# A selective-scan stage: input statistics of six units taken ahead of the scan, the gate split over ScalarE and GpSimd

## The chip, the cores and the metric

The kernel runs on one core of a Trainium2 chip. The metric is the device time of one execution in microseconds (us). The program has five stages one after the other; the change touches only the first, a selective state-space layer ("mamba") with the residual and the layer norm behind it. In the text PE is TensorE, DVE is VectorE, ACT is ScalarE, POOL is GpSimd and SP is the engine that issues most transfers.

## The reference, cut to the first stage

```
x = _layernorm(x + _L0_attn_ref(x, ...), axis=-1)        # x: 16 sequences x 256 steps x 128

# _L0_attn_ref, with 256 channels and 16 states for each:
xn    = (x - mu) * rsqrt(var + 1e-05) * norm_w + norm_b
xz    = xn @ in_proj_w;  x_b, z = xz[..., :256], xz[..., 256:]
x_b   = silu(causal_conv4(x_b, conv_w) + conv_b)
x_dbl = x_b @ x_proj_w                                    # delta_in, B_mat, C_mat
delta = softplus(delta_in @ dt_proj_w + dt_proj_b)
dA    = exp(delta[..., None] * -exp(A_log))
dBx   = (delta * x_b)[..., None] * B_mat[:, :, None, :]
h_t   = dA_t * h_(t-1) + dBx_t;   y_t = einsum('bdn,bn->bd', h_t, C_t)
y     = (y + x_b * D_param) * silu(z)                     # the gate
return y @ out_proj_w + residual
```

## The kernel before

`mamba_stage` works in eight units of two sequences (512 columns). Time lies along the free dimension, and the 256 channels are two halves j of 128 partitions. The 16 states are taken two at a time, so a unit has 16 slots: for each half j, eight pairs of states. Every engine runs the same list of slots S (unit u, place `at` = 0 to 15) in program order, and semaphores tie the engines together. One slot does this:

- ACT: `decay` makes dA for the slot two ahead (two Exp).
- PE: `spread` writes the B rows for the slot two ahead into one of three PSUM tiles `dBx`; then `add_up` adds the products of the slot two behind into the PSUM tile `yps`, which collects y over the eight slots of a half.
- DVE: `times_b` multiplies the next slot's `dBx` by `du`, then `scan` runs the recurrence over the present slot (128x1024).
- POOL: `times_c` multiplies the scan's result `h` by the C rows into `g` (128x1024).

Four buffers of dA, h and g let ACT run ahead and POOL lag. Between slots lie the steps that prepare unit u+1 and finish unit u-1:

- Preparing: input statistics on DVE (`stats_of` behind slot 13, two units ahead), `inverse_std` on POOL (slot 14), `normalise` on ACT (slot 15), then on PE `turn` (slot 0), `project_x` (slots 1 to 4), `project_z` (5, 6), `project_bc` (8) and `project_delta` (9, 11). They share one PSUM tile `wk`, which ACT empties each time (`take_x`, `take_z`, `silu`, `take_bc`, `soft`, `log`). POOL does `split` before its slot 10, `small` and `delta` before slots 11, 2 and 3, and `delta_x` before slots 12 and 4.
- Finishing: the gate, y times silu(z), is one DVE multiplication that reads `yps` from PSUM: for half 0 behind scan 9, for half 1 behind scan 1 of the next unit. `out` on PE stands in slot 13, `residual` on DVE behind scan 14, the output statistics behind scan 15, `inverse_std` for them on POOL behind slot 1.

An engine that waits at one step holds back everything behind it in its list: on PE, an `add_up` that waits for g holds back the next slot's `spread`, and in slot 13 `out`. `add_up` of a new half also waits until `yps` has been read.

Of the kernel before, what the change touches and what calls it, by code (L numbers as in the profile page):

```python
# [12 lines left out]
P = 128  # L13
# [157 lines left out]
def mamba_stage(nc, x_in, x_out, w):  # L171
# [15 lines left out]
    with Stage(nc, "mb") as s:  # L187
# [23 lines left out]
        rstd = s.sb("rstd", [P, NT])  # L211
        shift = s.sb("shift", [P, NT])
        xz = [s.sb(f"xz{k}", [P, 2 * H, N]) for k in range(2)]
        dl = [s.sb(f"dl{j}", [P, UB, T]) for j in range(H)]
# [9 lines left out]
        h = [s.sb(f"h{k}", [P, 2, N]) for k in range(R)]  # L224
        g = [s.sb(f"g{k}", [P, 2, N]) for k in range(R)]
        yg = [s.sb(f"yg{k}", [P, H, N]) for k in range(2)]
        r = s.sb("r", [P, NT, D])
# [10 lines left out]
        x_ld = [s.sem(f"x_ld{k}") for k in range(XR)]  # L238
        c_st, st = s.sem("c_st"), s.sem("st")
        c_ld = [s.sem(f"c_ld{i}") for i in range(Q)]  # L240
        B_done, dA_done, dBx_done, h_done = s.sem("B_done"), s.sem("dA_done"), s.sem("dBx_done"), s.sem("h_done")
        g_done, y_done = s.sem("g_done"), s.sem("y_done")
        var_done, xn_done, in_own, out_own = s.sem("var_done"), s.sem("xn_done"), s.sem("in_own"), s.sem("out_own")
# [7 lines left out]
        shift_done, oshift_done = s.sem("shift_done"), s.sem("oshift_done")  # L251
        ovar_done, xo_done, dve_own = s.sem("ovar_done"), s.sem("xo_done"), s.sem("dve_own")
        block = s.block()

# [26 lines left out]
        def unit(u):  # L281
            return 0 <= u < U

        @block.sync
        def _(sp):
# [3 lines left out]
            for k in range(1, XR):  # L289
                sp.dma_start(xt[k][:], x_in[k]).then_inc(x_ld[k], 16)  # L290

            def store_c(v):
# [26 lines left out]
        def _(pe):  # L319
# [20 lines left out]
            def add_up(S):  # L340

                u, j, i = parts(S)
                if i == 0:
                    if S == 0:
                        pe.wait_ge(setup, 3)
                    ahead(pe, gate_done, H * u + j)
                    pe.matmul(yps[:], skip[:, j, :], xz[u % 2][:, j, :], start=True, stop=False)
                pe.wait_ge(g_done, S + 1)
                for e in range(2):
                    m = pe.matmul(yps[:], ident[:], g[S % R][:, e, :], start=False, stop=(i == Q - 1 and e == 1))  # L350
                m.then_inc(y_done, 1)
# [82 lines left out]
        def _(sc):  # L434
# [73 lines left out]
            def normalise(src, rstd, shift, out, done):  # L508
                for t in range(NT):
                    a = A(out[:, t, :], src[:, t, :], ACT.Identity, bias=shift[:, t:t + 1], scale=rstd[:, t:t + 1])  # L510
                a.then_inc(done, 1)

            for S, u, at in slots():
                if running(S + 2):
                    decay(S + 2)
                if unit(u - 2) and at == 3:
                    sc.wait_ge(oshift_done, u - 1)
                    ahead(sc, st, 16 * (u - 2))
                    normalise(r, orstd, oshift, xo, xo_done)
                if unit(u + 2) and at == 15:  # L520
                    sc.wait_ge(shift_done, u + 3)
                    ahead(sc, xnT_mm, u + 2)
                    normalise(xt[(u + 2) % XR], rstd, shift, xn, xn_done)
                if unit(u + 1):
# [25 lines left out]
        def _(dve):  # L550
# [40 lines left out]

            def gate(u, j):
                dve.wait_ge(y_done, u * SL + Q * (j + 1))
                ahead(dve, out_mm, u - 1)
                V.tensor_tensor(yg[u % 2][:, j, :], yps[:], xz[u % 2][:, H + j, :], ALU.mult).then_inc(gate_done, 1)

            def residual(w_):
# [13 lines left out]
            for S, u, at in slots():  # L611
                if running(S + 1):
                    times_b(S + 1)
                if running(S):
                    scan(S)
                if unit(u) and at == 9:
                    gate(u, 0)
                if unit(u - 1):
                    if at == 1:
                        gate(u - 1, 1)  # L620
                    if at == 14:
                        residual(u - 1)
                    if at == 15:
                        dve.wait_ge(r_done, u)
                        stats_of(r, ostats, omv, ovar_done)
                if unit(u + 2) and at == 13:
                    v = u + 2
# [9 lines left out]
        def _(pool):  # L637
# [3 lines left out]
            def inverse_std(mv, rstd, shift, own, n, done):  # L641
                G.tensor_scalar(rstd[:], mv[:, :, 1], EPS, None, ALU.add).then_inc(own, 1)
                pool.wait_ge(own, 3 * n + 1)
                G.tensor_tensor(rstd[:], rstd[:], half_neg[:].broadcast_to([P, NT]), ALU.pow).then_inc(own, 1)
                pool.wait_ge(own, 3 * n + 2)
# [12 lines left out]
            def split(v):  # L658
                b = bc[v % 2]
                pool.wait_ge(shift_done, v + 1)  # L660
                ahead(pool, g_done, (v - 1) * SL + 10)
# [23 lines left out]
            def delta_x(v, j):  # L685
# [3 lines left out]
                                ALU.mult).then_inc(du_done, 1)  # L689

            for S, u, at in slots():
                if unit(u + 1):
                    if at == 10:
# [13 lines left out]
                if running(S):  # L707
                    times_c(S)
                if unit(u + 2) and at == 14:
                    pool.wait_ge(var_done, u + 3)  # L710
                    ahead(pool, xn_done, u + 2)
                    inverse_std(mv, rstd, shift, in_own, u + 2, shift_done)
                if unit(u - 2) and at == 1:
                    pool.wait_ge(ovar_done, u - 1)
                    ahead(pool, xo_done, u - 2)
                    inverse_std(omv, orstd, oshift, out_own, u - 2, oshift_done)

# [2129 lines left out]
```

## Time and profile before

| | |
|---|---|
| time, median of 3 runs | 1588.74 us (1585.91 to 1589.31) |
| time of the profiled execution | 1581.66 us |
| its span from first to last instruction | 1579.7 us |
| granted TensorE clock over the span | 0.878 |
| busy over the whole span | PE 77%, DVE 68%, POOL 59%, ACT 57% |
| first stage | from 0 to about 542 us |
| one unit of it in the steady part | 58.4 to 60.2 us |

Busy shares of the whole span mix five stages with different limits; what the change is worth is read from the first 542 us. In the rows further down a line shows the start and the duration of an instruction, its engine and source line, and in brackets how long the engine had stood idle before it and what ended the idle time.

### The profile page before, as it was taken

The page shows a single profiled execution, that of the slowest core. Times are in us where ns is not written, and L with a number is a line of the kernel's source. Part 1 is how long each engine was busy: PE and PEld are TensorE (multiplying, and loading weights), DVE is VectorE, ACT ScalarE, POOL GpSimd, SP SyncE. Part 2 cuts the span into 40 slices and gives each one's busy share as a digit, 9 for nine tenths or more (in the row PEclk, how much of TensorE's full clock was granted, in tenths as well). Part 3 has the DMA queues.
Part 4 walks back from the last instruction along what each step waited for, and adds up shares of the span by engine and source line. Part 5 has one row for each costly group of instructions (what it writes and reads, how often), then busy time and mean ns, then how long its engine had stood idle before and what let it go on. Part 6 is the DMA issues. An engine that isn't in the chain of part 4 may idle for free. (4 is left out here: it accounts for less than half of the span.)

```text
span 1579.7 us, 22671 instructions
## 1 busy us (share of the span) xinstructions
PE 1216.5 (77%) x7378; PEld 695.5 (44%) x7378; DVE 1068.9 (68%) x2024; ACT 906.2 (57%) x1510; POOL 939.2 (59%) x1011
## 2 busy tenths in 40 slices
PE   4789889889887589999834776289999998456652
PEld 2234434434442335666632776145555554334421
DVE  1699999999989445667642565266767665258862
ACT  3686686687684146555502665046666667256663
POOL 1688998998988303444427245476666661146664
PEclk9699999999999899999967999589999999655555
DMA  4121231231220200000072300100000000100000
GB/s 140 63 94 41 94 108 45 90 103 48 86 94 20 84 16 7 11 10 11 1 219 71 82 26 24 40 11 12 15 16 15 12 9 10 40 14 21 14 14 20
DMA packets 60450, 73.11 MB, mean 46 GB/s; under 512 B 7216, under 2 KB 48880, under 8 KB 59952
## 3 DMA queue, kind: packets, MB, share of 16 engines
q1 hardware_dynamic: 56880, 65.03, 13.0%
q0 software_dynamic: 2304, 4.79, 0.8%
q10 hardware_dynamic: 1152, 1.85, 0.3%
q8 instruction: 61, 1.00, 0.3%
q14 instruction: 53, 0.43, 0.1%
HBM read 57.62 MB, written 14.04 MB: 45 GB/s over the span
## 5 line engine op out<-in xcount | busy, mean ns | idle before, releaser
L656 POOL TENSOR_TENSOR mb_g<-mb_h,mb_crep 128x1024 f32<-128x1024 f32 x128 | 300.4, 2361 | 57.5 <-DVE mb_h L587 48.7
L587 DVE TENSOR_TENSOR_SCAN mb_h<-mb_dA,mb_dBx 128x1024 f32<-128x1024 f32 x128 | 291.5, 2277 | 9.2 <-issue 8.6
L350 PE MATMUL mb_yps<-mb_g,mb_ident 128*128 128x512 f32 x512 | 250.0, 612 | 28.2 <-POOL mb_g L656 28.2
L580 DVE TENSOR_TENSOR mb_dBx<-mb_du,mb_dBx 128x1024 f32<-128x1024 f32 x128 | 155.0, 1211 | 40.9 <-POOL mb_du L688 31.5
L460 ACT ACTIVATE mb_dA<-mb_dl,mb_a_neg 128x510 f32<-128x510 f32 x256 | 166.4, 710 | 24.1 <-DVE mb_h L587 23.9
L2001 DVE TENSOR_REDUCE sa_mx<-sa_mps 128x3 f32<-128x384 f32 x256 | 130.5, 552 | 55.0 <-PE sa_mps L1811 52.6
L1928 ACT ACTIVATE sa_p<-sa_sps 128x384 f32<-128x384 f32 x256 | 112.2, 493 | 94.8 <-PE sa_sps L1827 93.1
L350 PEld LDWEIGHTS mb_yps<-mb_g,mb_ident 128*128 128x128 f32 x512 | 97.4, 194 | 122.7 <-issue 69.7
L1060 POOL TENSOR_TENSOR xa_e<-xa_e,xa_rc 128x1024 f32<-128x1024 f32 x32 | 60.9, 1902 | 135.0 <-DVE xa_rc L1021 135.0
L337 PE MATMUL mb_dBx<-mb_bc,mb_sel 128*128 128x512 bf16 x256 | 79.2, 393 | 11.2 <-DVE mb_h L587 11.0
L1018 DVE TENSOR_REDUCE xa_sm<-xa_e 128x16 f32<-128x1024 f32 x32 | 39.0, 1220 | 63.3 <-ACT xa_e L962 63.3
L2657 POOL TENSOR_SCALAR tl_hq<-tl_hr 128x512 bf16<-128x512 f32 x32 | 61.5, 1921 | 18.2 <-ACT tl_hr L2426 16.2
L855 PE MATMUL xa_sps<-xa_kall,xa_xT 128*128 128x512 f32 x128 | 64.8, 631 | 7.1 <-ACT xa_xT L939 7.1
L370 PE MATMUL mb_wk<-mb_xnT,mb_w_tap 128*128 128x512 f32 x128 | 63.8, 625 | 1.8 <-ACT mb_xz L472 0.9
L890 PE MATMUL xa_ops<-xa_vp,xa_pT 128*128 128x128 f32 x512 | 62.4, 276 | 1.7 <-ACT xa_pT L957 1.1
L337 PEld LDWEIGHTS mb_dBx<-mb_bc,mb_sel 128*128 128x128 bf16 x256 | 23.9, 100 | 84.0 <-issue 52.8
L890 PEld LDWEIGHTS xa_ops<-xa_vp,xa_pT 128*128 128x128 f32 x512 | 59.6, 192 | 2.1 <-ACT xa_pT L957 1.3
L2347 PE MATMUL tl_tps<-tl_identb,tl_hq 128*128 128x128 bf16 x128 | 16.6, 311 | 56.4 <-POOL tl_hq L2657 56.4
L957 ACT ACTIVATE xa_pT<-xa_tp 128x1024 f32<-128x1024 f32 x32 | 32.7, 1023 | 42.7 <-PE xa_tp L869 42.7
L1425 PE MATMUL ff_hps<-ff_xsT,ff_w1t 128*128 128x128 f32 x320 | 44.6, 286 | 14.6 <-DVE ff_hb L1578 14.6
L472 ACT ACTIVATE mb_xz<-mb_wk,mb_conv_b 128x512 f32<-128x512 f32 x16 | 11.0, 687 | 74.0 <-PE mb_wk L370 74.0
L1811 PE MATMUL sa_mps<-sa_mask_q,sa_identb 128*128 128x256 bf16 x256 | 51.6, 284 | 0.0
(407 smaller groups left out, 2994.2 us busy)
## 6 DMA issues: line engine op xcount, KB each, us to landing
mb_crep<-mb_c_rows SPq DMA_DIRECT2D x64, 512.0 KB, 3.9
ff_w<-ff_w_w SPq DMA_DIRECT2D x2, 2048.0 KB, 10.6
x_sorted<-ff_xs SPq DMA_DIRECT2D x1, 2640.0 KB, 12.6
ff_xs<-x_sorted SPq DMA_DIRECT2D x10, 264.0 KB, 5.1
mb_xt<-x SPq DMA_DIRECT2D x8, 256.0 KB, 4.1
x<-mb_xo SPq DMA_DIRECT2D x8, 256.0 KB, 2.3
xa_xt<-x SPq DMA_DIRECT2D x16, 128.0 KB, 2.1
sa_xt<-x SPq DMA_DIRECT2D x16, 128.0 KB, 2.1
```

The lines of the kernel that those rows point to most:

```text
L337: m = pe.matmul(dBx[S % RP][:, e, :], sel[:, 2 * i + e, :], bc[u % 2][:], start=True, stop=True)
L350: m = pe.matmul(yps[:], ident[:], g[S % R][:, e, :], start=False, stop=(i == Q - 1 and e == 1))
L370: m = pe.matmul(wk[:], w_tap[:, c, j * P:(j + 1) * P], xnT[:, :, c:c + T], start=(c == 0), stop=(c == DC - 1))
L460: a = A(dA[S % R][:, e, :, 1:], dl[j][:, :, 1:], ACT.Exp, scale=a_neg[:, j, 2 * i + e:2 * i + e + 1])
L580: V.tensor_tensor(dBx[S % RP][:], du[j][:].unsqueeze(1).broadcast_to([P, 2, N]), dBx[S % RP][:], ALU.mult).then_inc(dBx_done, 1)
L587: V.tensor_tensor_scan(h[S % R][:].rearrange("p e n -> p (e n)"), dA[S % R][:].rearrange("p e b t -> p (e b t)"), dBx[S % RP][:].rearrange ...
L656: G.tensor_tensor(g[S % R][:], h[S % R][:], crep[:, 2 * i:2 * i + 2, :], ALU.mult).then_inc(g_done, 1)
L855: m = pe.matmul(sps[q][:, c, :], xT[u % 2][:, q * P:(q + 1) * P], kall[:, u, 8 * c:8 * c + 8, :], start=True, stop=True)
L890: m = pe.matmul(ops[:, q * D:(q + 1) * D], pT[i % PR][:, a, :], vp[u % VR][:, a, :], start=(a == 0), stop=(a == PAIRS - 1))
L1928: A(p[q % 2][:, h % 4, :], sps[h % 2][:, 0:3 * P], ACT.Exp).then_inc(exp_done, 1)
L2001: V.tensor_reduce(mx[:, h, :], mps[(NH * u + h) % MR][:, 0:3 * P].rearrange("p (b k) -> p b k", k=P), axis=AX.X, op=ALU.max).then_inc(max_ ...
L2657: G.tensor_scalar(hq[k][:, t, :], hr[k][:, t, :], ROUND, 127.0, ALU.subtract, ALU.min).then_inc(hq_done, 1)
```

## The change

Three things are different. The input statistics and the inverse standard deviations of units 2 to 7 are computed once, before the first scan; six more transfers bring these inputs into the `h` buffers, which are unused then, and the steps behind slots 13 (DVE) and 14 (POOL) are gone for those units. The gate is divided: ACT copies the finished `yps` into a new SBUF tile `yc` (`take_y`), and POOL multiplies `yc` by silu(z) before `split` in slot 10 and before `small` in slot 2. PE's next half waits for the copy (`y_taken`) instead of the gate.

```diff
+        rest = [h[k // 2][:, k % 2, :].rearrange("p (t d) -> p t d", d=D) for k in range(REST)]
...
+            for k in range(REST):
+                sp.dma_start(rest[k], x_in[k + 2]).then_inc(rest_ld, 16)
...
-                    ahead(pe, gate_done, H * u + j)
+                    ahead(pe, y_taken, H * u + j)
...
+            def take_y(u, j):
+                sc.wait_ge(y_done, u * SL + Q * (j + 1))
+                ahead(sc, gate_done, H * (u - 1) + j + 1)
+                A(yc[j][:], yps[:], ACT.Copy).then_inc(y_taken, 1)
...
+                if unit(u) and at == 9:
+                    take_y(u, 0)
+                if unit(u - 1) and at == 1:
+                    take_y(u - 1, 1)
...
-            def gate(u, j):
-                dve.wait_ge(y_done, u * SL + Q * (j + 1))
-                ahead(dve, out_mm, u - 1)
-                V.tensor_tensor(yg[u % 2][:, j, :], yps[:], xz[u % 2][:, H + j, :], ALU.mult).then_inc(gate_done, 1)
...
+                if u == -1 and at == 14:
+                    dve.wait_ge(rest_ld, 16 * REST)
+                    for k in range(REST):
+                        for t in range(NT):
+                            i = V.bn_stats(stats_r[:, k * NT + t, :], rest[k][:, t, :])
+                    then(i)
+                    for t in range(REST * NT):
+                        i = V.bn_aggr(mv_r[:, t, :], stats_r[:, t, :])
+                    i.then_inc(var_done, 1)
-                if unit(u + 2) and at == 13:
+                if u < 0 and unit(u + 2) and at == 13:
...
+            def gate(u, j):
+                pool.wait_ge(y_taken, H * u + j + 1)
+                ahead(pool, out_mm, u - 1)
+                G.tensor_tensor(yg[u % 2][:, j, :], yc[j][:], xz[u % 2][:, H + j, :], ALU.mult).then_inc(gate_done, 1)
+                pool.wait_ge(gate_done, H * u + j + 1)
...
+                if unit(u) and at == 10:
+                    gate(u, 0)
+                if unit(u - 1) and at == 2:
+                    gate(u - 1, 1)
...
-                if unit(u + 2) and at == 14:
+                if u < 0 and unit(u + 2) and at == 14:
...
+                if u == -1 and at == 15:
+                    pool.wait_ge(var_done, 3)
+                    inverse_std(mv_r, rstd_r, shift_r, in_own, 2, shift_done)
```

First place, POOL around slot 10 of unit 1 (the first row holds `times_c` of slots 4 to 9, then comes `split` in three rows, `times_c` of slot 10, and `small`). Before:

```order
L656 TENSOR_TENSOR mb_g<-mb_h,mb_crep 128x1024 x6
L664 TENSOR_TENSOR mb_bcf<-mb_bcf,mb_bc 64x512
L666 CAST mb_bc<-mb_bcf 64x512
L668 TENSOR_TENSOR mb_bc<-mb_bcf,mb_bc 32x512
L656 TENSOR_TENSOR mb_g<-mb_h,mb_crep 128x1024
L675 TENSOR_TENSOR mb_sp_v<-mb_sp_t,mb_sp_v 128x512
```

Now:

```order
L681 TENSOR_TENSOR mb_g<-mb_h,mb_crep 128x1024 x6
L719 TENSOR_TENSOR mb_yg<-mb_yc,mb_xz 128x512
L689 TENSOR_TENSOR mb_bcf<-mb_bcf,mb_bc 64x512
L691 CAST mb_bc<-mb_bcf 64x512
L693 TENSOR_TENSOR mb_bc<-mb_bcf,mb_bc 32x512
L681 TENSOR_TENSOR mb_g<-mb_h,mb_crep 128x1024
L700 TENSOR_TENSOR mb_sp_v<-mb_sp_t,mb_sp_v 128x512
```

The gate of half 0 (L719) now stands ahead of `split`, and everything behind it on POOL moves back by one instruction.

Second place, POOL from slot 1 to slot 3 in unit 2, behind `times_c` of slot 1 (first row; the four small rows are `inverse_std` of the output statistics). Before:

```order
L656 TENSOR_TENSOR mb_g<-mb_h,mb_crep 128x1024 x3
L642 TENSOR_SCALAR mb_orstd<-mb_omv 128x4
L644 TENSOR_TENSOR mb_orstd<-mb_orstd,mb_half_neg 128x4
L646 TENSOR_TENSOR mb_oshift<-mb_omv,mb_orstd 128x4
L648 TENSOR_SCALAR mb_oshift<-mb_oshift 128x4
L675 TENSOR_TENSOR mb_sp_v<-mb_sp_t,mb_sp_v 128x512
L677 TENSOR_TENSOR mb_sp_v<-mb_sp_v,mb_sp_l 128x512
```

Now:

```order
L681 TENSOR_TENSOR mb_g<-mb_h,mb_crep 128x1024 x6
L667 TENSOR_SCALAR mb_orstd<-mb_omv 128x4
L669 TENSOR_TENSOR mb_orstd<-mb_orstd,mb_half_neg 128x4
L671 TENSOR_TENSOR mb_oshift<-mb_omv,mb_orstd 128x4
L673 TENSOR_SCALAR mb_oshift<-mb_oshift 128x4
L719 TENSOR_TENSOR mb_yg<-mb_yc,mb_xz 128x512
L700 TENSOR_TENSOR mb_sp_v<-mb_sp_t,mb_sp_v 128x512
L702 TENSOR_TENSOR mb_sp_v<-mb_sp_v,mb_sp_l 128x512
```

The gate of half 1 stands between `inverse_std` and `small`; the row of `times_c` is longer because the four rows of the input statistics that stood inside it are gone.

Third place, DVE from scan 13 to `residual` behind scan 14 in unit 1. Before:

```order
L587 SCALAR_TENSOR_TENSOR mb_h<-mb_dA,mb_dBx 128x1024
L605 BN_STATS mb_stats<-mb_xt 128x6 x4
L608 BN_AGGR mb_mv<-mb_stats 128x2 x4
L580 TENSOR_TENSOR mb_dBx<-mb_du,mb_dBx 128x1024
L587 SCALAR_TENSOR_TENSOR mb_h<-mb_dA,mb_dBx 128x1024
L600 SCALAR_TENSOR_TENSOR mb_r<-mb_xt,mb_wk 128x512
```

Now:

```order
L612 SCALAR_TENSOR_TENSOR mb_h<-mb_dA,mb_dBx 128x1024
L605 TENSOR_TENSOR mb_dBx<-mb_du,mb_dBx 128x1024
L612 SCALAR_TENSOR_TENSOR mb_h<-mb_dA,mb_dBx 128x1024
L620 SCALAR_TENSOR_TENSOR mb_r<-mb_xt,mb_wk 128x512
L605 TENSOR_TENSOR mb_dBx<-mb_du,mb_dBx 128x1024
```

The eight small instructions of the input statistics are gone from the slots of units 0 to 5, and `residual` comes that much sooner in DVE's list.

## Rows read from the trace of the kernel before

**Rows 1.** One steady unit: length, busy us (instructions) of PE, PEld, DVE, ACT, POOL; clock, DMA.

```profile
149.20:208.09 58.89, 53.27 (x153) 24.23 (x154) 57.24 (x52) 44.53 (x68) 53.59 (x35) 1.00 0.24 81
```

**Rows 2.** Waits of DVE from 90 to 480 us: total, times, longest.

```profile
DVE mb_r L600 <- PE mb_wk L381: 7.5, 3, 4.1
```

**Rows 3.** Timeline of unit 1, slots 9 to 14, POOL, PE and DVE.

```profile
149.36 2.35 POOL L656 TENSOR_TENSOR mb_g<-mb_h,mb_crep 128x1024 f32<-128x1024 f32 x1 [2.13 <-DVE mb_h L587]
157.51 1.27 POOL L675 TENSOR_TENSOR mb_sp_v<-mb_sp_t,mb_sp_v 128x512 f32<-128x512 f32 x1
161.43 2.36 POOL L656 TENSOR_TENSOR mb_g<-mb_h,mb_crep 128x1024 f32<-128x1024 f32 x1
163.84 1.98 PE L350 MATMUL mb_yps<-mb_g,mb_ident 128*128 128x512 f32 x4 [3.26 <-POOL mb_g L656]
165.66 1.95 PE L381 MATMUL mb_wk<-mb_w_out,mb_yg 128*128 128x128 f32 x16
165.32 2.27 DVE L587 TENSOR_TENSOR_SCAN mb_h<-mb_dA,mb_dBx 128x1024 f32<-128x1024 f32 x1
167.65 0.69 DVE L600 SCALAR_TENSOR_TENSOR mb_r<-mb_xt,mb_wk 128x512 f32<-128x512 f32 x1
```

**Rows 4.** Timeline of unit 6, DVE at `residual`.

```profile
467.10 0.69 DVE L600 SCALAR_TENSOR_TENSOR mb_r<-mb_xt,mb_wk 128x512 f32<-128x512 f32 x1 [4.13 <-PE mb_wk L381]
```

**Rows 5.** Timeline of unit 2, slots 1 to 9.

```profile
179.59 2.36 POOL L656 TENSOR_TENSOR mb_g<-mb_h,mb_crep 128x1024 f32<-128x1024 f32 x1 [0.93 <-issue]
186.52 2.36 POOL L656 TENSOR_TENSOR mb_g<-mb_h,mb_crep 128x1024 f32<-128x1024 f32 x1
189.12 1.88 PE L350 MATMUL mb_yps<-mb_g,mb_ident 128*128 128x512 f32 x4
198.88 0.60 ACT L477 ACTIVATE mb_xz<-mb_wk 128x512 f32<-128x512 f32 x1 [1.30 <-PE mb_wk L389]
205.89 2.29 DVE L587 TENSOR_TENSOR_SCAN mb_h<-mb_dA,mb_dBx 128x1024 f32<-128x1024 f32 x1 [1.54 <-issue]
```

**Rows 6.** Timeline of unit 3, PE's weight load for `add_up` of slot 2.

```profile
247.96 0.30 PEld L350 LDWEIGHTS mb_yps<-mb_g,mb_ident 128*128 128x128 f32 x2 [0.46 <-POOL mb_g L656]
```

**Rows 7.** Prices: DVE's gate and what follows it, a POOL multiplication, ACT's copies.

```profile
179.37 0.67 DVE L595 TENSOR_TENSOR mb_yg<-mb_yps,mb_xz 128x512 f32<-128x512 f32 x1
179.95 1.22 DVE L580 TENSOR_TENSOR mb_dBx<-mb_du,mb_dBx 128x1024 f32<-128x1024 f32 x1
158.86 1.27 POOL L677 TENSOR_TENSOR mb_sp_v<-mb_sp_v,mb_sp_l 128x512 f32<-128x512 f32 x1
L477 ACT ACTIVATE mb_xz<-mb_wk 128x512 f32<-128x512 f32 x14 | 8.3, 594 | 14.4 <-PE mb_wk L389 14.4
```

**Rows 8.** Timeline of unit 1, DVE's input statistics and what follows them.

```profile
163.03 0.84 DVE L605 BATCH_NORM_STATS2 mb_stats<-mb_xt 128x6 f32<-128x128 f32 x4
164.21 1.21 DVE L580 TENSOR_TENSOR mb_dBx<-mb_du,mb_dBx 128x1024 f32<-128x1024 f32 x1
```

**Rows 9.** Timeline of the start, DVE and POOL.

```profile
46.30 1.23 DVE L580 TENSOR_TENSOR mb_dBx<-mb_du,mb_dBx 128x1024 f32<-128x1024 f32 x1 [31.54 <-POOL mb_du L688]
46.67 1.05 POOL L644 TENSOR_TENSOR mb_rstd<-mb_rstd,mb_half_neg 128x4 f32<-128x4 f32 x1
54.33 2.35 POOL L656 TENSOR_TENSOR mb_g<-mb_h,mb_crep 128x1024 f32<-128x1024 f32 x1 [6.00 <-DVE mb_h L587]
```

**Rows 10.** PE's wait at `turn` in unit 2; in unit 1 the second gate, then `spread` of slot 2.

```profile
175.75 0.66 PE L359 MATMUL mb_wk<-mb_ident,mb_xn 128*128 128x128 f32 x4 [1.69 <-ACT mb_xn L510]
120.17 0.69 DVE L595 TENSOR_TENSOR mb_yg<-mb_yps,mb_xz 128x512 f32<-128x512 f32 x1
121.68 0.59 PE L337 MATMUL mb_dBx<-mb_bc,mb_sel 128*128 128x512 bf16 x2
```

**Rows 11.** Unit 3, slots 13 and 14: PE's busy us (instructions), clock, DMA; then DVE's `residual`.

```profile
281.40:287.00 5.60, 5.59 (x22) 0.70 0.45 162
286.90 0.69 DVE L600 SCALAR_TENSOR_TENSOR mb_r<-mb_xt,mb_wk 128x512 f32<-128x512 f32 x1 [1.72 <-PE mb_wk L381]
```

More of the change, by code:

```diff
@@ L212, in mamba_stage @@
         shift = s.sb("shift", [P, NT])
+        REST = U - 2
+        stats_r = s.sb("stats_r", [P, REST * NT, 6])
+        mv_r = s.sb("mv_r", [P, REST * NT, 2])
+        rstd_r = s.sb("rstd_r", [P, REST * NT])
+        shift_r = s.sb("shift_r", [P, REST * NT])
         xz = [s.sb(f"xz{k}", [P, 2 * H, N]) for k in range(2)]
@@ L225, in mamba_stage @@
         g = [s.sb(f"g{k}", [P, 2, N]) for k in range(R)]
+        yc = [s.sb(f"yc{j}", [P, N]) for j in range(H)]
         yg = [s.sb(f"yg{k}", [P, H, N]) for k in range(2)]
@@ L238, in mamba_stage @@
         x_ld = [s.sem(f"x_ld{k}") for k in range(XR)]
-        c_st, st = s.sem("c_st"), s.sem("st")
+        c_st, st, rest_ld = s.sem("c_st"), s.sem("st"), s.sem("rest_ld")
         c_ld = [s.sem(f"c_ld{i}") for i in range(Q)]
         B_done, dA_done, dBx_done, h_done = s.sem("B_done"), s.sem("dA_done"), s.sem("dBx_done"), s.sem("h_done")
+        y_taken = s.sem("y_taken")
         g_done, y_done = s.sem("g_done"), s.sem("y_done")
@@ L520, in _ @@
                 if unit(u + 2) and at == 15:
-                    sc.wait_ge(shift_done, u + 3)
-                    ahead(sc, xnT_mm, u + 2)
-                    normalise(xt[(u + 2) % XR], rstd, shift, xn, xn_done)
+                    v = u + 2
+                    sc.wait_ge(shift_done, min(v, 2) + 1)
+                    ahead(sc, xnT_mm, v)
+                    if v < 2:
+                        normalise(xt[v % XR], rstd, shift, xn, xn_done)
+                    else:
+                        sc.wait_ge(x_ld[v % XR], 16 * (v // XR + 1))
+                        tiles = slice((v - 2) * NT, (v - 1) * NT)
+                        normalise(xt[v % XR], rstd_r[:, tiles], shift_r[:, tiles], xn, xn_done)
                 if unit(u + 1):
@@ L615, in _ @@
                     scan(S)
-                if unit(u) and at == 9:
-                    gate(u, 0)
                 if unit(u - 1):
-                    if at == 1:
-                        gate(u - 1, 1)
                     if at == 14:
@@ L643, in inverse_std @@
                 pool.wait_ge(own, 3 * n + 1)
-                G.tensor_tensor(rstd[:], rstd[:], half_neg[:].broadcast_to([P, NT]), ALU.pow).then_inc(own, 1)
+                G.tensor_tensor(rstd[:], rstd[:], half_neg[:].broadcast_to([P, rstd.shape[1]]), ALU.pow).then_inc(own, 1)
                 pool.wait_ge(own, 3 * n + 2)
@@ L659, in split @@
                 b = bc[v % 2]
-                pool.wait_ge(shift_done, v + 1)
+                pool.wait_ge(shift_done, min(v, 2) + 1)
                 ahead(pool, g_done, (v - 1) * SL + 10)
```

## The prediction

> **What bounds the kernel now.** I read the busy time by unit first, then who waits for whom, then the timeline of single units, because an average over a unit hides which wait ends last at each place. In a steady unit DVE is busy 57.24 of 58.89 us, PE 53.27 and POOL 53.59 [rows 1]. DVE looks like the limit, and the change takes work from it. But three engines within 4 us of each other, running lists in a fixed order, can take turns at setting the pace, so each stretch has to be followed by itself.
>
> Stretch A runs from scan 9 to `residual` behind scan 14. POOL has no backlog at its start: `times_c` of slot 9 begins at 149.36 after POOL waited 2.13 us for the scan [rows 3]. Then POOL works through `split`, slot 10, `small`, `delta` and slot 11, which ends at 161.43 + 2.36 = 163.79. PE has stood idle 3.26 us for exactly this and starts `add_up` at 163.84; `out` follows at 165.66 and ends at 165.66 + 1.95 = 167.61; `residual` starts on DVE at 167.65 [rows 3]. DVE's own work, scan 14, ended at 165.32 + 2.27 = 167.59 [rows 3]. So the chain POOL, PE, DVE and DVE's own list arrive within 0.06 us of each other. The reader is to see that DVE's full list is no proof here: shorten it, and it waits for POOL. Unit 6 shows that without any change. There are no input statistics left to take there, and DVE does not get ahead: it waits 4.13 us at `residual` [rows 4], more than half of the 7.5 us that it lost there in all from 90 to 480 us [rows 2].
>
> Stretch B, from `residual` to scan 1 of the next unit, is DVE's alone: POOL has caught up by the end of it, and waits 0.93 us before slot 1 [rows 5].
>
> Stretch C runs from scan 1 to scan 9. POOL does slot 1 at 179.59, `inverse_std`, `small`, and slot 2 from 186.52 to 188.88; PE takes that product at 189.12, 0.24 us later [rows 5]. In unit 3 PE even waits 0.46 us for it [rows 6]. From there PE goes on without a gap to `project_z`, ACT waits 1.30 us for that, takes z at 198.88, applies silu, and only then makes the decays for slot 9; scan 9 starts at 205.89 after DVE stood idle 1.54 us [rows 5]. POOL's list and PE's are level in this stretch, and DVE waits for them at its end.
>
> **The change part by part.** *DVE loses* 16 gates, each worth 179.95 - 179.37 = 0.58 us of its list [rows 7], and six sets of input statistics at 164.21 - 163.03 = 1.18 us [rows 8]. That is 9.3 + 7.1 = 16.4 us of DVE work. In stretch A it takes 0.58 + 1.18 us from a list that then arrives 1.8 us ahead of POOL and PE; in stretch C 0.58 us from one that already waits. I count nothing for it in the seven units 0 to 6, and 2 x 0.58 us in the last one, where no next unit is prepared, POOL keeps up and DVE has no wait.
>
> *POOL gains* a gate before `split` and one before `small`. A two-input 128x512 multiplication in a chain of dependent ones costs 158.86 - 157.51 = 1.35 us from start to start [rows 3, 7]; the shape is the same, so both bounds are this row. It stands ahead of the two chains just described.
> - Stretch A, units 0 to 6: the full 1.35 us, slack 0.06. 7 x 1.35 = 9.45 us.
> - Stretch C, units 2 to 6: between 1.35 - 0.24 = 1.11 and 1.35 us. I take 1.25, because unit 3 shows no slack: 5 x 1.25 = 6.25 us. Unit 0 has no such gate. In unit 1 no output statistics are due yet, and the missing `inverse_std`, of which the power alone is 1.05 us [rows 9], makes most of the room.
>
> *The inverse of the input statistics* leaves slot 14 of POOL. It was in a place where POOL catches up anyway, so POOL gains nothing there. But ACT no longer waits for it, and PE's wait of 1.69 us at `turn` [rows 10] goes. In units 2 to 6 POOL's chain is then the later one. In unit 1 PE started `spread` of slot 2 at 121.68, 1.51 us after scan 1 had made way for the gate at 120.17 [rows 10]; a gain between 0 and 1.51 us, I take 1.3, since that lateness runs through to scan 9.
>
> *ACT gains* two copies of 128x512 out of PSUM, 0.594 us each [rows 7]. At slot 9 ACT would otherwise wait for PE's `project_delta`, at slot 1 it runs ahead of DVE, so I count nothing; uncovered they would cost 0.6 us a place, about 8 us in all. PE's next half waits for the copy instead of the gate, at about the same time.
>
> *At the start* DVE waits 31.54 us for the first `du` [rows 9]. The 24 rows of statistics cost 6 x 1.18 = 7.1 us and fit, even if their six transfers land late; if that cover were gone they would cost those 7.1 us. POOL takes the power of 24 columns where it took 4 in 1.05 us: between 1.05 and 6 x 1.05 = 6.3 us, against 6.00 us of idle time before its first product [rows 9]. I take it as hidden; at the upper end it delays the first product by about 1 us.
>
> *At the end* nothing hides the last gate: copy plus POOL's product replace DVE's, 0.594 + 1.27 - 0.67 = 1.2 us more [rows 7], which cancels the 1.16 us gained in the last unit.
>
> *PE's clock.* PE's idle time ahead of slot 13's `add_up` grows from 3.26 us [rows 3] to about 4.3, part of the 1.35 us being spent one slot earlier. After that idle time the granted clock stayed at 1.00 in units 1, 2 and 4 and fell in units 0, 3, 5 and 6; in unit 3 it was 0.70 in slots 13 and 14 and `residual` came 1.72 us late [rows 11], so stretches of PE ran at 1.2 GHz instead of 2.4. Longer idle time can only make that more frequent. I let it fall in two of the three units that were spared: 2 x 1.7 = 3.4 us. The bounds are 0 and, if every unit lost what unit 6 lost beyond its missing statistics (4.13 - 1.18 = 2.95 us [rows 4, 8]), three times 2.95 and two times 1.2, that is 11.2 us.
>
> The sum: 9.45 + 6.25 - 1.3 + 3.4 + 0 = 17.8 us. The profiled execution took 1581.66 us with a span of 1579.7; it would take 1599.5. It lies 7.1 us under the median of 1588.74, and the stage does not explain that difference, so I add the sum to the median: 1606.5, given as 1606.
>
> Against this stands a reading by busy share. The row has DVE at 57.24 of 58.89 us [rows 1]. The Trainium skill, "Perfetto Trace Analysis", section "Identifying the Most-Contended Engine", says that the engine with the highest occupancy is the bottleneck and is to be optimised first; that is what the change does, and by it the 16.4 us would come off. The trace does not bear it out at the places where DVE has less to do (unit 6, above).
>
> **The rivals.**
> - *DVE sets the pace after all, and the kernel gets faster.* Its whole list shrinks: 16.4 us less, 1.2 us more at the end, so 1573.5. For it: DVE's busy share. Against: the 4.13 us wait in unit 6. It decides if POOL's two chains have more than 1.35 us to spare; they show 0.06 and at most 0.24. Chance 0.16.
> - *Only the gate in slot 10 counts*, because PE's recovered 1.69 us at `turn` loosens stretch C enough: 9.45 - 1.3 and 0 to 3.4 us for the clock, about 10 us more, 1598.7. Against: the product of slot 2 comes from POOL, however early PE is. Chance 0.11.
> - *The clock falls everywhere and stays down longer*: 17.8 - 3.4 + 11.2 = 25.6 us, 1614.3. Chance 0.10.
> - *Losses and gains cancel*: the gates cost POOL half of what the row says or DVE gains half of its list. Chance 0.08.
>
> **How the numbers follow.** My forecast, 11 to 22 us slower, has 0.55. About 0.2%, 3.2 us, is what a measurement of this kernel can tell from no change. Slower takes the forecast, the slot-10 case and the clock case: 0.55 + 0.11 + 0.10 = 0.76; same 0.08; faster 0.16. The range 1584 to 1620 leaves out most of the faster case and the far end of the clock case, together about 0.2. The likeliest case by itself spans 1600 to 1611.
>
> **What would show it.** In the profile of the changed kernel DVE should wait about 3 us for PE at `residual` in every unit from 1 to 6, and one to two us at `times_b` of slot 7 for `spread`; POOL's idle time per unit should stay at scan 9 and scan 1 and nowhere in slots 10 to 12; PE's wait before slot 13's `add_up` should be over 4 us; a unit should last 61 to 63 us; PE should no longer wait for ACT at `turn`. DVE idle before the first scan should shrink by about 7 us with the first scan no later. I am wrong if a unit lasts less than 58 us with DVE busy throughout, which would mean that POOL's lists have room that I did not see, or if ACT's copies show up as waits of PE or POOL.

## Result, and the profile after

The changed kernel takes 1601.7 us (median of 6 runs) against 1583.93 us for the kernel before (median of 6): ratio 1.0098, 95% interval 1.0070 to 1.0126, 17.8 us slower by the medians. Its profiled execution took 1606.14 us with a span of 1604.2. In it the first stage ends 19.2 us later than in the profile of before (561.41 instead of 542.18). The untouched stages behind it add another 5.2 us in this pair; the medians differ by 17.8 us in all, so I take these 5.2 us as scatter between runs, and the account below is that of the first stage.

One unit of the profile after, with the columns of [rows 1]:

```profile
145.52:208.85 63.33, 55.99 (x153) 25.28 (x152) 55.02 (x41) 45.23 (x70) 54.52 (x34) 0.95 0.23 76
```

DVE has 2.2 us less to do than in [rows 1], POOL 0.9 more, and the unit is 4.4 us longer. All waits of DVE from 90 to 500 us, to be held against [rows 2]; the last line is the one for `times_b` in the kernel before, from 90 to 480 us:

```profile
DVE mb_r L620 <- PE mb_wk L391: 29.8, 6, 5.6
DVE mb_dBx L605 <- PE mb_dBx L347: 11.9, 8, 2.4
DVE mb_h L612 <- issue: 8.5, 7, 1.3
...
DVE mb_dBx L580 <- PE mb_dBx L337: 1.4, 2, 1.0
```

`residual` waits in all six units, 5.0 us each, where before it waited 7.5 us in three; `times_b` waits for `spread` 11.9 us instead of 1.4. Stretch A of unit 2 in the timeline (scan 9, then POOL's list, then PE, then `residual`), which answers to [rows 3]:

```profile
208.85 2.29 DVE L612 TENSOR_TENSOR_SCAN mb_h<-mb_dA,mb_dBx 128x1024 f32<-128x1024 f32 x1 [1.26 <-issue]
...
211.22 2.36 POOL L681 TENSOR_TENSOR mb_g<-mb_h,mb_crep 128x1024 f32<-128x1024 f32 x1 [2.31 <-DVE mb_h L612]
213.55 1.26 POOL L719 TENSOR_TENSOR mb_yg<-mb_yc,mb_xz 128x512 f32<-128x512 f32 x1
214.89 1.16 POOL L689 TENSOR_TENSOR mb_bcf<-mb_bcf,mb_bc 64x512 f32<-64x512 f32 x1
...
224.28 2.35 POOL L681 TENSOR_TENSOR mb_g<-mb_h,mb_crep 128x1024 f32<-128x1024 f32 x1
...
226.69 3.56 PE L360 MATMUL mb_yps<-mb_g,mb_ident 128*128 128x512 f32 x4 [3.82 <-POOL mb_g L681]
230.08 1.95 PE L391 MATMUL mb_wk<-mb_w_out,mb_yg 128*128 128x128 f32 x16
...
232.07 0.69 DVE L620 SCALAR_TENSOR_TENSOR mb_r<-mb_xt,mb_wk 128x512 f32<-128x512 f32 x1 [4.39 <-PE mb_wk L391]
```

Two things hold `residual` back. From the product of slot 9 to that of slot 11 POOL takes 224.28 - 211.22 = 13.06 us instead of 161.43 - 149.36 = 12.07 [rows 3]. And PE, which waited 3.82 us, then does the four products of `add_up` in 3.56 us, where [rows 3] has 1.98. That is the granted clock, here for 12 us of PE from 10 us behind scan 9 on, in units 1 to 6 (busy us, clock, DMA):

```profile
155.52:167.52 12.00, 8.04 (x18) 0.75 0.25 88
218.85:230.85 12.00, 8.02 (x22) 0.86 0.27 88
281.28:293.28 12.00, 8.02 (x18) 0.78 0.25 87
344.89:356.89 12.00, 8.02 (x21) 0.86 0.27 88
407.44:419.44 12.00, 8.03 (x18) 0.78 0.26 87
471.10:483.10 12.00, 8.03 (x21) 0.86 0.25 87
```

A mean between 0.5 and 1.0 is a mixture of 1.2 and 2.4 GHz: the clock falls in every unit. Stretch C of unit 2, to be held against [rows 5]: the gate, the product of slot 2, PE's wait for it.

```profile
185.93 1.26 POOL L719 TENSOR_TENSOR mb_yg<-mb_yc,mb_xz 128x512 f32<-128x512 f32 x1
189.85 2.36 POOL L681 TENSOR_TENSOR mb_g<-mb_h,mb_crep 128x1024 f32<-128x1024 f32 x1
192.26 1.98 PE L360 MATMUL mb_yps<-mb_g,mb_ident 128*128 128x512 f32 x4 [1.01 <-POOL mb_g L681]
```

The start and the last unit (the second `times_b` row has its wait in the last unit, where none was expected):

```profile
45.73 1.23 DVE L605 TENSOR_TENSOR mb_dBx<-mb_du,mb_dBx 128x1024 f32<-128x1024 f32 x1 [19.22 <-POOL mb_du L713]
48.20 4.18 POOL L669 TENSOR_TENSOR mb_rstd_r<-mb_rstd_r,mb_half_neg 128x24 f32<-128x24 f32 x1
53.76 2.35 POOL L681 TENSOR_TENSOR mb_g<-mb_h,mb_crep 128x1024 f32<-128x1024 f32 x1 [0.68 <-DVE mb_h L612]
511.72 1.23 DVE L605 TENSOR_TENSOR mb_dBx<-mb_du,mb_dBx 128x1024 f32<-128x1024 f32 x1 [2.26 <-PE mb_dBx L347]
```

### The profile page after: what moved, and what is told of

It is laid out like the page before. It is cut to its first block and busy times, and to the rows that moved or that the text cites. A ratio compares the mean times of both kernels' runs of the same rounds, so it can differ in the third digit from the quotient of the medians.

```text
span 1604.2 us, 22684 instructions
## 1 busy us (share of the span) xinstructions
PE 1221.1 (76%) x7378; PEld 698.3 (44%) x7378; DVE 1058.8 (66%) x2008; ACT 914.6 (57%) x1526; POOL 953.9 (59%) x1007
## 5 line engine op out<-in xcount | busy, mean ns | idle before, releaser
L360 PE MATMUL mb_yps<-mb_g,mb_ident 128*128 128x512 f32 x512 | 257.6, 628 | 38.7 <-POOL mb_g L681 38.6
L605 DVE TENSOR_TENSOR mb_dBx<-mb_du,mb_dBx 128x1024 f32<-128x1024 f32 x128 | 154.9, 1210 | 40.9 <-PE mb_dBx L347 21.7
L470 ACT ACTIVATE mb_dA<-mb_dl,mb_a_neg 128x510 f32<-128x510 f32 x256 | 166.5, 710 | 15.0 <-DVE mb_h L612 11.3
L1671 POOL DMA_INDIRECT x_sorted<-ah_tokens,ff_slot x32 | 31.5, 986 | 38.1 <-DVE ff_ended L1588 28.8
```

The costliest lines, as they stand in the source:

```text
L470: a = A(dA[S % R][:, e, :, 1:], dl[j][:, :, 1:], ACT.Exp, scale=a_neg[:, j, 2 * i + e:2 * i + e + 1])
L605: V.tensor_tensor(dBx[S % RP][:], du[j][:].unsqueeze(1).broadcast_to([P, 2, N]), dBx[S % RP][:], ALU.mult).then_inc(dBx_done, 1)
```

## The experiments

Theory: the chain POOL, PE, `residual` was level with DVE's list, so the gates on POOL are paid in full and DVE's shorter list brings nothing; PE's clock, which falls behind its idle time, costs something on top. First rival: DVE sets the pace. Second rival: POOL is simply full.

Lengths in us from the timelines of the profiled runs: A is the start of `residual` minus the start of scan 9 (mean of units 1 to 6), B from there to scan 1, C from scan 1 to scan 9 (mean of units 2 to 6). Ratios are to the kernel before on the same chip.

| kernel | A | B | C | stage end | median | ratio (95%) |
|---|---|---|---|---|---|---|
| before | 21.7 | 9.5 | 28.5 | 542.2 | 1583.9 to 1589.1 | 1 |
| after | 23.8 | 9.5 | 29.7 | 561.4 | 1601.7 | 1.0098 (1.0070 to 1.0126) |
| statistics ahead only | 23.1 | 9.5 | 28.4 | 549.3 | 1589.6 | 1.0013 (0.9987 to 1.0039) |
| gate divided only | 23.9 | 9.5 | 29.7 | 563.8 | 1604.82 | 1.0126 (1.0099 to 1.0154) |
| copy on ACT, product on DVE | 23.6 | 9.5 | 28.4 | 552.0 | 1592.77 | 1.0035 (1.0009 to 1.0060) |
| POOL's gates in slots 14 and 6 | 23.3 | 9.5 | 31.0 | 563.9 | 1605.07 | 1.0109 (1.0082 to 1.0135) |
| after, extra products on PE | 21.6 | 9.5 | 29.7 | 547.9 | 1589.05 | 1.0019 (0.9997 to 1.0041) |
| before, extra products on PE | 20.6 | 9.5 | 28.5 | 536.8 | 1576.24 | 0.9934 (0.9909 to 0.9958) |
| before, slot 11 first | 20.3 | 9.7 | 28.6 | 535.1 | 1573.99 | 0.9923 (0.9892 to 0.9953) |
| everything moved | 22.7 | 9.8 | 28.2 | 549.3 | 1591.92 | 1.0041 (1.0025 to 1.0058) |
| statistics ahead, slot 11 first | 19.3 | 10.4 | 28.4 | 532.8 | 1576.27 | 0.9917 (0.9886 to 0.9948) |
| everything moved, output earlier | 20.0 | 11.1 | 28.2 | 541.6 | 1586.44 | 0.9978 (0.9953 to 1.0002) |
| after, slot 11 first | 18.8 | 11.3 | 29.7 | 543.5 | 1586.75 | 0.9978 (0.9955 to 1.0001) |

**The two halves of the change apart.** Statistics ahead, gate on DVE as before; and the gate divided, statistics in their old places. The cut shows the first of the two, with remarks behind #.

```diff
-                if unit(u) and at == 10:
-                    gate(u, 0)          # POOL; likewise take_y on ACT
+                if unit(u) and at == 9:
+                    gate(u, 0)          # DVE, from yps, as before
```

> The statistics are taken ahead as in the changed kernel, the gate stays on DVE as before. Theory (POOL's list sets the pace in the stretches scan 9 to residual and scan 1 to scan 9): DVE's 7.1 us less list only become waits at residual of about 1.2 us a unit; ratio to before between 0.997 and 1.002, 1579 to 1587 us. Rival 1 (DVE's list sets the pace): 7.1 us less, ratio 0.9955, 1577 us. Rival 2 (the six early transfers and the moved statistics are what makes the changed kernel slow): ratio near 1.010, 1600 us.

> The gate is divided as in the changed kernel, the statistics stay in slots 13 and 14 as before. Theory: about as slow as the changed kernel, ratio 1.009 to 1.013 (1598 to 1605 us), with waits at residual smaller by up to 1.2 us where DVE does its statistics meanwhile. Rival 1 (DVE's list): 9.3 us less and 1.2 us more at the end, ratio 0.995. Rival 2 (early transfers and statistics): ratio 1.00.

Taking 7.1 us off DVE's list gave no gain: the interval of the ratio holds 1, and the first rival's 0.9955 lies outside it. The waits of DVE (90 to 490 us), unit 3's PE, and PE's busy us, clock and DMA during its `add_up` in the kernel with the statistics alone moved show where it went:

```profile
DVE mb_r L621 <- PE mb_wk L391: 21.7, 6, 4.1
...
283.55 3.78 PE L360 MATMUL mb_yps<-mb_g,mb_ident 128*128 128x512 f32 x4 [3.26 <-POOL mb_g L686]
287.13 2.93 PE L391 MATMUL mb_wk<-mb_w_out,mb_yg 128*128 128x128 f32 x16
...
283.55:287.33 3.78, 3.78 (x5) 0.50 0.42 139
```

The wait at `residual` grew from 7.5 to 21.7 us, by twice what DVE saved. PE waits 3.26 us, exactly as in [rows 3], but here its clock is at 0.50 afterwards: from the start of `add_up` to the end of `out` it takes 290.06 - 283.55 = 6.51 us, where it took 167.61 - 163.84 = 3.77. So the wait of PE did not change, and the clock fell all the same. The division of the gate alone carries the whole loss; C lengthens by 1.2 us with it and not without it.

**Which half of the divided gate costs.** ACT copies, DVE multiplies the copy in slots 10 and 2; POOL has no gate. The cut is held against DVE's gate in the kernel before.

```diff
-                V.tensor_tensor(yg[u % 2][:, j, :], yps[:], xz[u % 2][:, H + j, :], ALU.mult)
+                V.tensor_tensor(yg[u % 2][:, j, :], yc[j][:], xz[u % 2][:, H + j, :], ALU.mult)
```

> Statistics ahead and the copy on ACT as in the changed kernel, but DVE multiplies the copy, in slots 10 and 2; only POOL's share of the gate is taken back. Theory: ratio 0.997 to 1.003, 1579 to 1589 us, DVE's gate at 0.6 to 0.7 us. Rival 3 (ACT's copies and PE's wait for them cost, 0.6 us a place and more): ratio 1.005 or more, 1592 us or more. The Trainium skill, 'SBUF — State Buffer', says that a DVE instruction with two SBUF inputs and a GpSimd instruction that reads SBUF exclude each other; by that DVE's gate, now with two SBUF inputs, could take up to a whole product of POOL longer, 2.4 us, mostly in places where DVE would wait anyway.

C is back at 28.4 us, so ACT's copies cost nothing there, and POOL's product is the price of C. What is left of the loss, 0.35%, just above the expected range, stands in A. There PE waits a little less than in [rows 3], and `add_up` takes 3.78 us in each of units 1 to 6 (here unit 3), where it took that long in four of them with the statistics alone moved:

```profile
285.92 3.78 PE L360 MATMUL mb_yps<-mb_g,mb_ident 128*128 128x512 f32 x4 [3.13 <-POOL mb_g L690]
```

Whether ACT's copies cost anything in A beside this is not shown.

**The gates later on POOL**, behind the two chains.

```diff
-                if unit(u) and at == 10:
+                if unit(u) and at == 14:
                     gate(u, 0)
-                if unit(u - 1) and at == 2:
+                if unit(u - 1) and at == 6:
                     gate(u - 1, 1)
```

> The changed kernel with POOL's two gates moved to places where POOL waits for scans: ahead of its slots 14 and 6 instead of 10 and 2. Same work on every engine. Theory: the gates leave the two chains, PE's wait ahead of slot 13's add_up falls back to about 3.3 us, ratio 0.997 to 1.003, 1579 to 1589 us. Rival 4 (POOL is short of time as a whole, so the gate costs its 1.35 us wherever it stands; or the copies on ACT cost): ratio near 1.010, 1600 us.

The forecast of no loss failed: C became longer, 31.0 us. In A the wait of PE ahead of slot 13 fell back to 3.3 us as expected, but the clock fell behind it in units 1 to 5, and A stayed at 23.3 us. The waits of ACT, then of PE, from 90 to 490 us:

```profile
ACT mb_xz L487 <- POOL mb_yg L719: 27.4, 6, 5.0
...
PE mb_yps L360 <- POOL mb_g L681: 22.8, 7, 3.3
PE mb_wk L399 <- ACT mb_xz L487: 11.1, 5, 2.2
```

`take_z` for the next unit overwrites the z that the late gate still reads. The gate has an earliest place (its sum) and a latest one (that buffer), and the second had not been looked for.

**The clock.** Four (in the kernel before: three) extra products of 128x512 into the empty `wk`, whose result nobody uses, stand ahead of `add_up` in slot 13, where PE would be idle.

```diff
+                if running(S - LAG) and at == 13 and unit(u + 1):
+                    pe.wait_ge(rel_done, H * (u + 1) + H)
+                    for t in range(4):
+                        pe.matmul(wk[:], ident[:], xz[u % 2][:, 0, :], start=True, stop=True)
```

> The changed kernel with four more matmuls on PE, into the PSUM tile that out overwrites, ahead of slot 13's add_up in units 0 to 6, where PE stands idle for 3.8 us; their results are not used. Theory with a clock term (half or more of what the change costs in scan 9 to residual is PE at half rate after the idle time): that stretch falls from 23.2 to 24.4 us to about 21.5, PE's clock stays at 1.00 there, and the time falls by 10 to 15 us, ratio to before 1.001 to 1.005. Rival (POOL's 1.35 us at each place are the whole cost): the stretch stays above 23 us and the ratio near 1.010.

> The kernel before with three such matmuls at the same place; results not used. Theory with a clock term: scan 9 to residual is 20.5 to 20.7 us in all units from 1 to 6, where it was 22.3, 22.3 and 23.6 in three of them, so 5 to 8 us less, ratio 0.995 to 0.997. Rival: unchanged, ratio 0.999 to 1.001.

Unit 2 of the changed kernel with them, PE and `residual`, then PE's busy us, clock and DMA from scan 9 to `residual`:

```profile
220.07 3.70 PE L427 MATMUL mb_wk<-mb_xz,mb_ident 128*128 128x512 f32 x8 [0.29 <-ACT mb_sp_r L509]
223.62 1.98 PE L360 MATMUL mb_yps<-mb_g,mb_ident 128*128 128x512 f32 x4
225.44 1.95 PE L391 MATMUL mb_wk<-mb_w_out,mb_yg 128*128 128x128 f32 x16
227.43 0.69 DVE L624 SCALAR_TENSOR_TENSOR mb_r<-mb_xt,mb_wk 128x512 f32<-128x512 f32 x1 [2.81 <-PE mb_wk L391]
...
205.79:227.43 21.64, 20.54 (x63) 1.00 0.32 99
```

More work on PE made both kernels faster: the idle time is filled, `add_up` takes 1.98 us, and A is 21.6 us in all six units of the changed kernel. The granted clock from scan 9 to `residual` is 1.00 in every one of these units of both kernels. With the clock out of the way the gate's own cost in A is 21.64 - 20.64 = 1.0 us. The kernel before gained more than expected. In its unit 6 with extra products, where no statistics are left on DVE, `residual` waits and A is 20.67 us, as in the units that have them:

```profile
461.24 0.69 DVE L604 SCALAR_TENSOR_TENSOR mb_r<-mb_xt,mb_wk 128x512 f32<-128x512 f32 x1 [1.25 <-PE mb_wk L381]
```

That is the level chain at full clock.

**The order on POOL.** If it is that chain, its product of slot 11 should go ahead of `small` and `delta` of half 0, which are needed only for the next unit.

```diff
                     if at == 11:
-                        small(u + 1, 0)
-                        delta(u + 1, 0)
                     if at == 12:
+                        small(u + 1, 0)
+                        delta(u + 1, 0)
                         delta_x(u + 1, 0)
```

> The kernel before with POOL's times_c of slot 11 ahead of small and delta of the next unit instead of behind them; same work. Theory (POOL's list up to slot 11 sets the time of residual): PE no longer waits ahead of slot 13, scan 9 to residual is DVE's own 20.5 us in all units, 5 to 8 us less, ratio 0.995 to 0.997; PE's wait moves to slot 14, behind out. Rival 1 (DVE's list sets the pace already): ratio 0.999 to 1.001. Rival 5 (the same work of POOL's is late one slot further on, and the clock falls there): ratio 1.000 or above.

In the kernel before this alone gives 0.9923. Unit 3, PE and DVE:

```profile
279.58 1.95 PE L381 MATMUL mb_wk<-mb_w_out,mb_yg 128*128 128x128 f32 x16
...
284.78 3.46 PE L350 MATMUL mb_yps<-mb_g,mb_ident 128*128 128x512 f32 x4 [2.81 <-POOL mb_g L656]
284.97 0.66 DVE L600 SCALAR_TENSOR_TENSOR mb_r<-mb_xt,mb_wk 128x512 f32<-128x512 f32 x1
```

`out` ends at 281.53, 3.4 us ahead of `residual`, which no longer waits. The clock still falls, but behind `out`: `add_up` of the next slot takes 3.46 us. A is 20.52 us in units 1 to 5, hardly less than the 20.6 us that the old order has at full clock, and the intervals of the two ratios overlap; so most of this gain is the clock's price taken off the path to `residual`, not time of POOL's. Now DVE's list does set A, and its work must count. The same order with the statistics ahead:

> Statistics ahead, gate left on DVE, and POOL's product of slot 11 ahead of small and delta of half 0. Theory (the chain POOL, PE, DVE is what holds stretch A once DVE's list is shorter, and the idle time of PE in it brings the clock down): without small and delta ahead of the product of slot 11 the chain is shorter, PE waits less, DVE's own list sets the stretch. It is the list of the last unit, 18.7 to 19.4 us, where the same statistics ahead alone gave 22.1 to 23.5; with 9.5 and 28.4 us for the other two stretches a unit lasts 56.6 to 57.3 us against 58.4 with the order changed alone; ratio to the kernel before 0.983 to 0.988. Rival (POOL or ACT hold the stretch at 20.5 us whatever DVE does): no gain over the order changed alone, ratio 0.991 or more.

A falls to 19.3 us in every unit, 1.18 us below the 20.52 of units 1 to 5 with the order alone: the price of the statistics in [rows 8]. But B grows by 0.9 us, and the ratio missed its forecast of 0.983 to 0.988. Unit 3 behind `residual`:

```profile
284.24 3.77 ACT L470 ACTIVATE mb_dA<-mb_dl,mb_a_neg 128x510 f32<-128x510 f32 x6
...
285.66 2.29 DVE L608 TENSOR_TENSOR_SCAN mb_h<-mb_dA,mb_dBx 128x1024 f32<-128x1024 f32 x1 [0.82 <-DVE mb_dBx L601]
```

Scan 15 waits 0.82 us although its `times_b` had ended. The first two of ACT's six decays are the ones for slot 15; ACT began them only 1.4 us earlier, without having stood idle, and by the trace's single records they end at 285.57, 0.09 us before the scan starts. So the wait is for ACT's list, the next one in the row. These two kernels, and the kernel before with extra products, beat the kernel before; their intervals overlap, so nothing is decided between them, and that the statistics' 1.18 us are worth anything in time is not shown.

**The gate on POOL with the new order.** First with everything moved (gate of half 0 in slot 14, output inverse in slot 8, output normalisation in slot 13), then with the normalisation in slot 7 and its inverse in slot 5, then the changed kernel with the new order and nothing else.

```diff
-                if unit(u - 2) and at == 3:
+                if unit(u - 2) and at == 13:
                     sc.wait_ge(oshift_done, u - 1)
```

> The changed kernel with four of POOL's steps moved off the two chains: times_c of slot 11 ahead of small and delta, the gate of half 0 ahead of slot 14, the inverse of the output statistics (with ACT's normalise and the store behind it) from slot 1 to slot 8, the gate of half 1 stays in slot 2. Same work on every engine. Theory: scan 9 to residual is DVE's own list, about 19 us, scan 1 to scan 9 is 28 to 28.4 us, 10 to 18 us less than before, ratio 0.989 to 0.994. Rival 4 (POOL is short of time as a whole, the gate costs its 1.35 us wherever it stands): ratio 1.005 or more.

> As the version with everything moved, but the output normalisation stands at slot 7 of ACT instead of slot 13 (its inverse at slot 5 of POOL, the store at slot 8). Theory: the wait of 4.7 us at the residual was for ACT's reading of r in that place, and nothing else; it goes, stretch A falls from 23.5 to about 18.8 us, stretches B and C stay at 9.5 to 11.0 and 28.2 to 28.7: a unit of 56.5 to 58.5 us, ratio 0.986 to 0.996. Rival (POOL, now full at 55 us a unit, or ACT, holds the stretch itself): stretch A stays over 21 us, ratio 1.000 or more.

> The changed kernel with one thing more: POOL's product of slot 11 ahead of small and delta of half 0; its gates stay in slots 10 and 2. Theory (the gate costs in stretch A only because small and delta stand between it and the product of slot 11): DVE sets stretch A at 18.8 to 20 us instead of 24.4, stretch C stays at 29.7, so that a unit lasts 58.0 to 59.2 us instead of 62.5 to 63.7; ratio 0.992 to 1.000. Rival (POOL is simply full, 54 to 55 us of work in a unit with waits that it can't make up): stretch B or C lengthens by what A gains, ratio 1.004 or more.

The first missed by a wait of its own making: `residual`, here that in unit 4, may overwrite `r` only when ACT has normalised it for the unit before, and ACT came to slot 13 late.

```profile
350.52 0.69 DVE L620 SCALAR_TENSOR_TENSOR mb_r<-mb_xt,mb_wk 128x512 f32<-128x512 f32 x1 [4.69 <-ACT mb_xo L520]
```

With the normalisation earlier that wait is gone, but A is 20.2 us in units 2 to 6, not 18.8, and B 11.1, and the forecast was missed again. In unit 1, where no output is due yet, A is 18.75; in units 2 to 6 `times_b` waits for `spread` and scan 13 for ACT's decays, here in unit 3:

```profile
271.09 1.23 DVE L605 TENSOR_TENSOR mb_dBx<-mb_du,mb_dBx 128x1024 f32<-128x1024 f32 x1 [0.55 <-PE mb_dBx L347]
...
279.66 2.29 DVE L612 TENSOR_TENSOR_SCAN mb_h<-mb_dA,mb_dBx 128x1024 f32<-128x1024 f32 x1 [0.47 <-ACT mb_dA L470]
```

The third has the A that the theory gave, 18.75 us, with C at 29.7 and B 1.8 us longer: the rival is right for a third of it. In both, scan 15 waits (first the kernel with the output earlier, then the changed kernel with the new order):

```profile
288.46 2.29 DVE L612 TENSOR_TENSOR_SCAN mb_h<-mb_dA,mb_dBx 128x1024 f32<-128x1024 f32 x1 [1.49 <-issue]
```

```profile
289.23 2.29 DVE L612 TENSOR_TENSOR_SCAN mb_h<-mb_dA,mb_dBx 128x1024 f32<-128x1024 f32 x1 [1.42 <-issue]
```

Here too the decays for scan 15 end 0.09 us before it starts (at 288.37 and 289.14 in the single records), so it is ACT's list again. Dividing the gate wins nothing: with the new order the gate on DVE is at 0.9917, on POOL at 0.9978, and these intervals do not overlap.

## Why the prediction was right, point by point

The sum came out, 17.8 us by the medians, and so did the main mechanism, the gate's price on POOL's two chains. That both figures are 17.8 is luck: the gate in A was put 3.75 us too dear, the clock's share of the profiled pair 3.4 us too cheap, and the other errors about cancel. The forecast time of 1606 us is 4.8 us above the measured one because the median of three runs it was built on is that much above the median of six. By positions in the two profiles (the kernels with extra products part gate from clock):

| term | predicted | first stage, profiled pair |
|---|---|---|
| gate in stretch A | 7 x 1.35 = 9.45 | 6 x 1.0 = 6.0, unit 0 -0.3 |
| gate in stretch C, units 2 to 6 | 6.25 | 6.0 |
| unit 1's gain at `turn` | -1.3 | -0.4 |
| clock | 3.4 | 6.8 |
| start up to scan 9 of unit 0 | 0 | -0.75 |
| last unit and end | 0 | 1.9 |
| sum | 17.8 | 19.2 |

- *DVE's shorter list brings nothing while the chain is level*: right, shown by the statistics ahead alone. Both halves of the sentence matter: with the new order on POOL the same 1.18 us a unit did count in A, though B gave 0.9 us of it back. Against the Trainium skill, "Perfetto Trace Analysis", section "Identifying the Most-Contended Engine", the runs say that the engine with the highest occupancy (DVE, 57.24 of 58.89 us [rows 1]) was not the one to relieve first; three rows of POOL's list in another order were worth 0.8%.
- *The gate in A, "the full 1.35 us, slack 0.06"*: too dear. POOL's list grew by 0.99 us, because two small gaps closed. Before, `split` began 151.85 - 149.36 = 2.49 us after the product of slot 9, and `small` 157.51 - 155.00 = 2.51 us after that of slot 10 [rows 3], so that a part of the gate's place had been idle time already:

```profile
151.85 1.16 POOL L664 TENSOR_TENSOR mb_bcf<-mb_bcf,mb_bc 64x512 f32<-64x512 f32 x1
...
155.00 2.36 POOL L656 TENSOR_TENSOR mb_g<-mb_h,mb_crep 128x1024 f32<-128x1024 f32 x1
```

  After, the gate begins 213.55 - 211.22 = 2.33 us after the one, and `small` 220.36 - 218.03 = 2.33 us after the other, 0.34 us less together:

```profile
218.03 2.36 POOL L681 TENSOR_TENSOR mb_g<-mb_h,mb_crep 128x1024 f32<-128x1024 f32 x1
220.36 1.27 POOL L700 TENSOR_TENSOR mb_sp_v<-mb_sp_t,mb_sp_v 128x512 f32<-128x512 f32 x1
```

  Unit 0 lost nothing: no `residual` waits there.
- *The gate in C*: right, 1.0 to 1.35 us in each of units 2 to 6. Unit 1's gain was put too high, 1.3 instead of 0.4 us; PE's wait at `turn`, which went, had been 0.52 us in that unit.
- *The clock*: that it would fall in more units is right, it fell in all; the size was half of the profiled one. The reason given, that "longer idle time can only make that more frequent", is not borne out. With the statistics alone moved PE waits the same 3.26 us and with ACT's copy 3.13, and the clock fell in every unit of these kernels too; in unit 0 of the kernel with the gate alone divided it stayed at 1.00 behind 3.82 us:

```profile
106.18 1.99 PE L358 MATMUL mb_yps<-mb_g,mb_ident 128*128 128x512 f32 x4 [3.82 <-POOL mb_g L664]
```

  What decides it stays open. So does its size in general: by medians the extra products take 1.0098 - 1.0019, or 12.5 us, off the changed kernel and 10.4 us off the kernel before, which leaves about 2 us for this term, with an uncertainty of some 7 from the three intervals, against 6.8 in the profiled pair. The kernel before loses clock too, and by these medians more in its usual run than in the profiled one.
- *The last unit, "POOL keeps up and DVE has no wait"*: wrong. DVE waited 2.26 us there, because the second gate of unit 6 stands in slot 2 of the last unit as well: its C is 28.8 us instead of 27.5; with the statistics alone moved it is 27.6. Together with the tail, 1.2 us as predicted, the end costs 1.9 us instead of 0.
- *The start*: right. The statistics hide in DVE's wait for `du`, now 19.22 instead of 31.54 us [rows 9]; with a new wait of 5.67 us for their transfers DVE's idle time before the first scan is about 7 us less, as forecast. The power of 24 columns took 4.18 us, between its bounds, and the first product of `h` came at 53.76 instead of 54.33. PE's wait for ACT at `turn` is gone.
- *The rivals*: that DVE sets the pace fell with the statistics ahead alone; that only slot 10 counts fell with C, which grew in the changed kernel and in that with the gate alone divided; that the clock falls everywhere is right as to the units, but its price of 11.2 us is not reached by the 6.8 of the profiled pair; that losses and gains cancel fell with the result.
- *What would show it*: `residual` waits 5.0 us, not 3, the clock being the difference (2.8 us with extra products); PE's wait ahead of slot 13 is 3.8 us, not over 4; the unit of 61 to 63 us is 62.4 to 63.7. The wait of one to two us at `times_b` of slot 7 came as forecast, 1.7 us in each of units 2 to 6. POOL does not wait in slots 10 to 12 of units 1 to 6, and neither PE nor POOL waits for ACT's copy `yc` from 90 to 500 us.

## What to carry to other kernels

When lists on several engines are level, taking work off the fullest moves nothing and putting work on another is paid at once; look for the order on the chain first, and only then shorten lists. PE's idle time can have a second price, the clock afterwards, which an account of waits alone leaves out; filling that time, or taking what follows it off the path, was worth more here than shortening the fullest list. Before an operation is moved later, list what overwrites its operands.

## What the runs showed of the hardware

Useless products in PE's idle time made the kernel before faster by 0.7% (ratio 0.9934) and the changed one by 0.8%. After the same idle time of 3.26 us PE ran `add_up` in 1.98 us in [rows 3] and in 3.78 us, at a granted clock of 0.50, in the kernel with the statistics ahead; after 3.82 us it took 1.99 us in the row of the gate alone divided and 3.56 in unit 2 of the changed kernel. So the length of the last gap alone does not tell whether the clock falls.

In the kernel with ACT's copy and DVE's product, the product with both inputs in SBUF took 1.05 us in slot 10, where it starts beside POOL's `split`, and the cast on POOL behind its start 0.95 instead of 0.61. In slot 2 the same product took 0.67 us, as with one input in PSUM [rows 7], although POOL's power of 128x4 ran all the while:

```profile
150.58 1.16 POOL L698 TENSOR_TENSOR mb_bcf<-mb_bcf,mb_bc 64x512 f32<-64x512 f32 x1
151.24 1.05 DVE L620 TENSOR_TENSOR mb_yg<-mb_yc,mb_xz 128x512 f32<-128x512 f32 x1
151.80 0.95 POOL L700 CAST mb_bc<-mb_bcf 64x512 bf16<-64x512 f32 x1
...
184.16 1.04 POOL L678 TENSOR_TENSOR mb_orstd<-mb_orstd,mb_half_neg 128x4 f32<-128x4 f32 x1
184.50 0.67 DVE L620 TENSOR_TENSOR mb_yg<-mb_yc,mb_xz 128x512 f32<-128x512 f32 x1
```

The Trainium skill, "SBUF — State Buffer", section "SBUF: two separate sides", has a DVE operation with two SBUF inputs and a GpSimd operation that reads SBUF exclude each other at a shared port, for the whole instruction of whichever starts first. The rows of slot 10 agree that they hinder each other, each by about 0.35 us; the pair of slot 2 does not show it.
